# Projection from X's high half alone, and a Gram product 512 columns wide for both score kinds

### Which function is being tuned?

```python
def _L1_gnn_ref(h, causal_mask, W_lang, W_grav, W_V, W_O, gate_logit, log_sigma):
    z_l = jnp.einsum('bnd,ed->bne', h, W_lang)
    z_g = jnp.einsum('bnd,ed->bne', h, W_grav)
    v = jnp.einsum('bnd,ed->bne', h, W_V)
    zn = z_l / jnp.maximum(jnp.linalg.norm(z_l, axis=-1, keepdims=True), EPS)
    A_l = jnp.maximum(jnp.einsum('bnd,bmd->bnm', zn, zn), 0.0) * not_eye
    sq = jnp.sum(z_g * z_g, axis=-1, keepdims=True)
    d2 = jnp.maximum(sq + jnp.swapaxes(sq, -1, -2) - 2.0 * jnp.einsum('bnd,bmd->bnm', z_g, z_g), 0.0)
    A_g = jnp.exp(-d2 / (2.0 * sigma * sigma)) * not_eye
    K = w_l * _row_stochastic_causal(A_l, causal_mask) + (1.0 - w_l) * _row_stochastic_causal(A_g, causal_mask)
    return jnp.einsum('bnd,ed->bne', jnp.einsum('bnm,bmd->bnd', K, v), W_O)

x = _layernorm(x + _L0_gnn_ref(x, ...))      # attention over features
x = _layernorm(x + _L1_gnn_ref(x, adj, ...))
x = _layernorm(x + _L2_gnn_ref(x, adj, adj, bias))
x = _layernorm(x + _L3_gnn_ref(x, adj, ...)) # as _L1
```

### Which lines change?

The low half of X no longer enters the projection, whose weights are now half of S in both triangles for the high part; it enters the Gram product instead, doubled by two new ScalarE copies. The Gram product takes Z of both kinds as one moving operand of 512 columns. PSUM banks now hold one row tile of both kinds rather than one kind. The order of work in the slots changes with it on all engines.

```diff
-        ZH = [[cut(t, 4 * k, 4 * k + 2, nodes) for k in range(2)] for t in ZS]
-        ZL = [[cut(t, 4 * k + 2, 4 * k + 4, nodes) for k in range(2)] for t in ZS]
+        XL2 = [cut(t, 2, 4, nodes) for t in VS]
+        GRAM_BANK = (0, 1)
+        VALUE_BANK = (3, 2)
...
+        def both_kinds(s, lo, e):
+            return ZS[s][:, 2 * lo + e // 2::4, (e % 2) * nodes:(e % 2 + 1) * nodes]
...
-            def project_hi(s, j, l, kind, es):
-                wh, wl = w_hi[l]["lg"[kind]], w_lo[l]["lg"[kind]]
-                for e in es:
-                    cols = slice(e * P, (e + 1) * P)
-                    for d in range(e + 1):
-                        if kind == 0 and d == e and e % 2 == 0:
-                            pe.wait_ge(hth_ready[s], j * 4 + (2 * l + e // 2 + 1))
-                        top = diag_hi(wl, d) if d == e else wh[:, d, cols]
-                        mm(project_bank(s, kind, e), top, HTH[s][:, d, :], start=(d == 0 and e % 2 == 0), stop=False)
-                        mm(project_bank(s, kind, e), wl[:, d, cols], HTH[s][:, d, :], start=False, stop=False)
-            def project_lo(s, j, l, kind, es):
-                wh = w_hi[l]["lg"[kind]]
-                for e in es:
-                    cols = slice(e * P, (e + 1) * P)
-                    for d in range(FT):
-                        if kind == 0 and e == 0 and d % 2 == 0:
-                            pe.wait_ge(htl_ready[s], j * 4 + (2 * l + d // 2 + 1))
-                        last = mm(project_bank(s, kind, e), wh[:, d, cols], HTL[s][:, d, :], start=False,
-                                  stop=(e % 2 == 1 and d == FT - 1))
+            def project_terms(s, l, kind, e, lo, ds):
+                w = (w_hi, w_lo)[lo][l]["lg"[kind]]
+                for d in ds:
+                    last = mm(project_bank(s, kind, e), w[:, d, e * P:(e + 1) * P], HTH[s][:, d, :],
+                              start=(not lo and d == 0 and e % 2 == 0), stop=(lo == 1 and e % 2 == 1 and d == e))
+                return last
+            def project_first(s, j, l):
+                pe.wait_ge(hth_ready[s], j * 8 + (4 * l + 1))
+                for e in (0, 1):
+                    project_terms(s, l, 0, e, 0, (0, 1))
+                project_terms(s, l, 0, 0, 1, (0,))
+                pe.wait_ge(hth_ready[s], j * 8 + (4 * l + 2))
+                for e in (0, 1):
+                    project_terms(s, l, 0, e, 0, (2, 3))
+                project_terms(s, l, 0, 1, 1, (0, 1)).then_inc(z_done[s], 1)
+            def project(s, j, l, kind, part):
+                if kind == 1:
+                    pe.wait_ge(htl_ready[s], j * 4 + (2 * l + part + 1))
+                for e in (2 * part, 2 * part + 1):
+                    project_terms(s, l, kind, e, 0, range(FT))
+                    last = project_terms(s, l, kind, e, 1, range(e + 1))
                 last.then_inc(z_done[s], 1)
...
-            def gram(s, j, l, kind, part=(0, 1)):
-                if 0 in part:
-                    pe.wait_ge(zl_ready[s], j * 8 + (4 * l + 2 * kind + 1))
-                    pe.wait_ge(zh_ready[s], j * 8 + (4 * l + 2 * kind + 2))
-                bank = psum[s][:, (3, 1)[kind], :]
-                for y in [(ZH, ZL)[h][s][kind] for h in part]:
-                    for e in range(FT):
-                        if y is ZL[s][kind] and e == 2:
-                            pe.wait_ge(zl_ready[s], j * 8 + (4 * l + 2 * kind + 2))
-                        for n in range(NT):
-                            last = mm(halves(bank)[:, n, :], y[:, e, n * P:(n + 1) * P], HTH[s][:, e, :],
+            def gram(s, j, l, m, part):
+                pe.wait_ge(zl_ready[s], j * 8 + (4 * l + part + 3))
+                pe.wait_ge(hth_ready[s], j * 8 + (4 * l + part + 3))
+                bank, cols = halves(psum[s][:, GRAM_BANK[m], :]), slice(m * P, (m + 1) * P)
+                es = (2 * part, 2 * part + 1)
+                for x, lo in ((HTH, 0), (HTH, 1), (XL2, 0)):
+                    for e in es:
+                        last = mm(bank, x[s][:, e, cols], both_kinds(s, lo, e),
+                                  start=(x is HTH and lo == 0 and e == 0), stop=(x is XL2 and e == FT - 1))
...
-            def symmetrise(s, j, l, kind):
-                pe.wait_ge(gram_copied[s], j * 6 + (3 * l + 2 * kind + 1))
+            def symmetrise(s, j, l):
+                for kind in range(2):
+                    if kind:
+                        pe.wait_ge(gram_copied[s], j * 8 + (4 * l + 4))
+                    else:
+                        pe.wait_ge(gram_copied[s], j * 8 + (4 * l + 2))
... (middle slot, TensorE)
-                project_hi(s, js, l, 0, (0, 1, 2, 3))
-                project_lo(s, js, l, 0, (0, 1))
-                project_lo(s, js, l, 0, (2, 3))
-                project_hi(s, js, l, 1, (0, 1))
+                project_first(s, js, l)
+                project(s, js, l, 0, 1)
+                project(s, js, l, 1, 0)
                 transpose_k(r, jr, 0)
-                project_lo(s, js, l, 1, (0, 1))
+                project(s, js, l, 1, 1)
                 mix_values(r, jr, 0)
-                project_hi(s, js, l, 1, (2, 3))
-                project_lo(s, js, l, 1, (2, 3))
-                gram(s, js, l, 0)
-                gram(s, js, l, 1)
-                symmetrise(s, js, l, 0)
+                for part in range(2):
+                    for m in range(NT):
+                        gram(s, js, l, m, part)
                 layer2(r, jr)
                 values_head(s, l, 0)
-                symmetrise(s, js, l, 1)
                 values_tail(s, l, 0)
+                symmetrise(s, js, l)
                 values_head(s, l, 1)
                 transpose_x(r, jr, 1)
                 values_tail(s, l, 1)
... (seam slot, TensorE, from the Gram product on)
-                gram(s, js, l, 0, (0,))
-                    aggregate(r, jn, (0, 1), jr)
-                gram(s, js, l, 0, (1,))
-                    aggregate(r, jn, (2, 3))
-                    softmax_sums(r, jn)
-                gram(s, js, l, 1)
-                    sum_rows(r, jn)
-                symmetrise(s, js, l, 0)
+                gram(s, js, l, 0, 0)
+                gram(s, js, l, 1, 0)
+                aggregate(r, jn, (0, 1), jr)
+                gram(s, js, l, 0, 1)
+                aggregate(r, jn, (2, 3))
+                softmax_sums(r, jn)
+                gram(s, js, l, 1, 1)
+                sum_rows(r, jn)
                 values_head(s, l, 0)
                 values_tail(s, l, 0)
+                symmetrise(s, js, l)
                 values_head(s, l, 1)
+                transpose_x(r, jn, 0)
                 values_tail(s, l, 1)
-                    transpose_x(r, jn, 0)
-                symmetrise(s, js, l, 1)
... (ScalarE)
+            def double_xl(s, j, l):
+                for h in range(2):
+                    act.wait_ge(htl_ready[s], j * 4 + (2 * l + h + 1))
+                    run(VS[s][:, 2 + h, :], plain(XL[s][:, h, :]), scale=2.0).then_inc(hth_ready[s], 1)
+
+            def copy_gram(s, j, l, m):
+                act.wait_ge(gram_done[s], j * 4 + (2 * l + m + 1))
+                run(M[s][:, (1, 3)[m], :], psum[s][:, GRAM_BANK[m], :]).then_inc(gram_copied[s], 1)
+
+            def shift_gram(s, j, l):
                 act.wait_ge(half_ready[s], j * 2 + (l + 1))
-                for n in range(NT):
-                    run(halves(M[s][:, 3, :])[:, n, :], halves(psum[s][:, 1, :])[:, n, :], ACT.Identity,
-                        bias=rnq[s][:, 1, n:n + 1]).then_inc(gram_copied[s], 1)
+                for m in range(NT):
+                    g = halves(M[s][:, (1, 3)[m], :])[:, 1, :]
+                    run(g, g, ACT.Identity, bias=rnq[s][:, 1, m:m + 1]).then_inc(gram_copied[s], 1)
... (VectorE, seam slot)
+                square(s, js, l, 0, 1)
+                square(s, js, l, 0, 0)
+                sum_squares(r, jn)
+                scale_agg(r, jn)
+                square(s, js, l, 1, 1)
+                squares_g(s, js, l)
+                add_x(r, jn)
+                norm_stats(r, jn, 0)
+                norm_var(r, jn, 0)
+                square(s, js, l, 1, 0)
                 squares_l(s, js, l)
+                norm_shift(r, jn, 0)
+                normalise(r, jn, 0)
+                split_v(s, js, l, 0)
                 spread_l(s, js, l)
                 cosine_start(s, js, l)
```

More of the change, by code:

```diff
@@ L511, in symmetrise @@
-            def symmetrise(s, j, l, kind):
-                pe.wait_ge(gram_copied[s], j * 6 + (3 * l + 2 * kind + 1))
-                bank, half = halves(psum[s][:, (3, 1)[kind], :]), halves(M[s][:, (1, 3)[kind], :])
-                for n in range(NT):
[L516 to L519, removed]
+            def project_terms(s, l, kind, e, lo, ds):
[4 more added lines that the diff above has]
+                return last
@@ new lines, in symmetrise @@
+            def symmetrise(s, j, l):
[4 more added lines that the diff above has]
```

(98 more changed lines are left out.)

163 lines of the change are left out of this document (59 added, 104 removed).

### What did one profiled run look like?

One profiled execution on the slowest core, in us unless ns is written; L12 is line 12 of the kernel. 1 busy time (PEld: TensorE's weight loads), 2 busy tenths in 40 slices (PEclk: granted clock), 3 DMA queues, 4 the chain that ended last, 5 costly groups with the idle time before them and its releaser, 6 DMA issues.

```text
span 2000.7 us, 33983 instructions
## 1 busy us (share of the span) xinstructions
PE 1970.4 (98%) x13052; PEld 1784.7 (89%) x13052; DVE 1646.4 (82%) x4367; ACT 1083.4 (54%) x2060; POOL 149.6 (7%) x199
## 2 busy tenths in 40 slices
PE   7999999999999999999999999999999999999998
PEld 6889899989989999898989989999998988989997
DVE  5678878888888888888888888888878888887886
ACT  5555546455554655546455554655546455554643
POOL 0000010100001000010100001000010100001001
PEclk9999999999999999999999999999999999999999
DMA  4100010010101000010000001001010000001000
GB/s 148 53 11 12 1 43 1 12 32 12 32 1 43 1 12 33 1 43 1 29 16 11 33 1 43 1 11 33 7 37 1 33 11 12 32 1 43 1 11 32
DMA packets 23666, 44.65 MB, mean 22 GB/s; under 512 B 2640, under 2 KB 2896, under 8 KB 23504
## 3 DMA queue, kind: packets, MB, share of 16 engines
q1 hardware_dynamic: 23504, 42.48, 6.3%
HBM read 25.70 MB, written 16.78 MB: 21 GB/s over the span
## 4 chain that ended last, share of the span: by engine, by line
PE 89%; DVE 4%; ACT 4%; issue 2%; DMA 0%; SPq 0%; POOLq 0%; POOL 0%; DVEq 0%; ACTq 0%
PE psum L505 12%; PE psum L490 12%; PE psum L341 11%; PE psum L480 7%; PE psum L479 7%; PE psum L349 7%; PE psum L431 6%; PE psum L345 5%; PE psum L538 5%; PE psum L532 4%; PE psum L531 4%; PE psum L435 3%; PE psum L517 2%; ACT full L717 2%; PE psum L581 1%
## 5 line engine op out<-in xcount | busy, mean ns | idle before, releaser
L1028 DVE TENSOR_TENSOR zs<-psum,zs 128x512 fp32r<-128x512 f32 (+1 forms) x456 | 265.5, 610 | 82.2 <-ACT zs L717 82.2
L717 ACT ACTIVATE zs<-psum 128x512 fp32r<-128x512 f32 (+1 forms) x456 | 233.7, 535 | 158.3 <-PE psum L490 102.0
L505 PE MATMUL psum<-xs,zs 128*128 128x256 f32 x2048 | 268.2, 284 | 0.0
L505 PEld LDWEIGHTS psum<-xs,zs 128*128 128x128 f32 x2048 | 256.1, 191 | 2.4
L717 ACT ACTIVATE vs<-psum 128x512 fp32r<-128x512 f32 x128 | 77.1, 602 | 282.0 <-PE psum L538 279.5
L349 PE MATMUL psum<-ident,full 128*128 128x128 f32 x1348 | 191.8, 274 | 5.1 <-DMA full<-in_L_gnn_wk_dram 5.0
L349 PEld LDWEIGHTS psum<-ident,full 128*128 128x128 f32 x1348 | 154.2, 141 | 31.4 <-DVE full L1122 11.1
L431 PE MATMUL psum<-vs,zs 128*128 128x512 f32 x512 | 141.9, 399 | 1.6 <-ACT vs L717 1.6
L341 PE MATMUL psum<-vs,zs 128*128 128x512 f32 x512 | 138.0, 391 | 1.1 <-DVE vs L1028 1.1
L1104 DVE BATCH_NORM_STATS2 stats<-full 128x6 f32<-128x512 f32 x192 | 129.9, 691 | 4.4
L1516 POOL TENSOR_TENSOR rnq<-sq_l,minus_half 128x2 f32<-128x2 f32 x64 | 60.1, 938 | 891.3 <-DVE sq_l L1256 891.3
(11 more groups left out here) (209 smaller groups left out, 5062.6 us busy)
## 6 DMA issues: line engine op xcount, KB each, us to landing
full<-in_x_dram SPq DMA_DIRECT2D x32, 512.0 KB, 3.6
out_dram<-full SPq DMA_DIRECT2D x31, 512.0 KB, 2.9
full<-in_L_gnn_W_lang_dram SPq DMA_DIRECT2D x2, 1024.0 KB, 5.3
full<-in_L_gnn_W_grav_dram SPq DMA_DIRECT2D x2, 1024.0 KB, 6.9
full<-in_L_gnn_W_O_dram SPq DMA_DIRECT2D x2, 1024.0 KB, 5.5
full<-in_L_gnn_W_V_dram SPq DMA_DIRECT2D x2, 1024.0 KB, 5.1
out_dram<-full SPq DMA_DIRECT2D x2, 256.0 KB, 2.0
full<-in_adj_dram SPq DMA_DIRECT2D x1, 256.0 KB, 2.6
```

The lines of the kernel that those rows point to most:

```text
L505: last = mm(halves(bank)[:, n, :], y[:, e, n * P:(n + 1) * P], HTH[s][:, e, :], start=(y is ZH[s][kind] and e == 0 and n == 0), stop=(y is ...
L717: return nc.scalar.activation(dst, src, func, **kw)
L1028: return tt(dst, src, plain(hi), ALU.subtract)
```

### What were the times without the change?

| what | before |
|---|---|
| median of three timed runs | 2003.62 us |
| span of the profiled execution (its own time was not listed beside the three) | 2000.7 us |
| TensorE matmul (PE) | 1970.4 us, 98%, 13052 instructions |
| TensorE weight load (PEld) | 1784.7 us, 89% |
| VectorE (DVE) | 1646.4 us, 82%, 4367 instructions |
| ScalarE (ACT) | 1083.4 us, 54%, 2060 instructions |
| GpSimd (POOL) | 149.6 us, 7% |
| PE's share of the chain that ended last | 89% |

### Did it help?

The edit hardly moved the run time (+0.19%).

The changed kernel takes 2006.88 us (median of 16 runs, 2005.8 to 2008.65) against 2003.28 us for the kernel before beside it: the ratio is 1.0019, with a 95% interval of 1.0012 to 1.0027. It is slower by 0.2%, where 1963 us were forecast. The profiled execution took 2007.79 us, its span is 2005.9 us.

A forecast was written before the change was run, and what follows sets the result against it. The prediction took TensorE to bound the kernel. From 2003.6 us it subtracted 50 us for matmuls and added 10 us for new waits in seam slots, giving 1963 us, range 1940 to 1990 us.

The forecast's parts named there:

- The matmul term: TensorE's projection and Gram product: matmuls go from 12.5 to 11.7 us per slot, 0.8 us less, 50 us in 64 slots.
- the term for new waits: Seam slots: the new order can only add TensorE waits, charged at 0.3 us for each of 32, some 10 us.
- a matmul taken out shortens the end: Whole kernel: TensorE is busy 30.7 to 31.0 of 31 us, so removal pays unless a wait takes its place.
- The strongest way to the other side: Seam's chain of scaling, norm and diagonal sums ends 2 us late in 32 slots: 64 us, 2018 us; slower 0.07.
- has room: ScalarE, with 14.7 to 19.2 us of work in 31 us slots, can take two copies more per slot.
- The placing of the transposes before the last third of the value product: Seam slot, called the tight place: X's transposes move ahead of these matmuls; covered by the 0.3 us charge per slot.

### Why was the prediction wrong?

**The main cause.** In each of 31 seam slots (those that also carry the attention layer of the next graph) two waits of TensorE opened: 0.85 us ahead of the transposes of the newly normalised X, and 0.86 us ahead of the k rows, the transposes for the attention layer's key terms. They cost 26.2 us each, 52 us in all, and ate the 50 us that the matmuls gave, so that the kernel took 2006.88 us against 2003.28. In these two stretches of the slot the time is set by chains of work on VectorE, ScalarE and GpSimd, and the new order made both chains longer.

**The matmul term was right.** Forecast: 0.8 us less in a slot, from starts 0.120 us (256 columns) and 0.228 us (512) apart, 50 us in all. A middle slot fell from 25.92 to 25.15 us. A seam slot's work for TensorE, without its waits, fell by 0.6 us, and some of what a wait costs is not in the listed idle time. The width alone is worth 0.3 us in a slot: with the Gram product cut into 256-column matmuls the kernel took 2024.35 us in place of 2006.88. In the words of the Trainium skill (Perfetto Trace Analysis, Matmuls), "larger matmuls are more efficient than smaller matmuls, when possible"; this agrees.

**The step that failed** is the term for new waits, put as "I charge 0.3 us for each of 32 seam slots, some 10 us". It measured 1.7 us in each of 31, 52 us. No row gave the 0.3 us. Behind it stood the sentence that a matmul taken out shortens the end, since TensorE is busy for 30.7 to 31.0 of 31 us. That share told that TensorE hardly waited, not by how much the others were ahead of it. The trace of before had that number, and it wasn't read:

```profile
1042.81 0.54 DVE L1122 TENSOR_SCALAR full<-full,mv,rstd 128x512 f32<-128x512 f32 x1
...
1043.40 1.09 PE L349 MATMUL psum<-ident,full 128*128 128x128 f32 x8
...
1019.01 0.22 DVE L1175 COPY full<-qmax_col 128x128 f32<-128x128 f32 x1
...
1019.75 1.15 PE L349 MATMUL psum<-ident,full 128*128 128x128 f32 x9
```

The normalisation (L1122) ended at 1043.35, and the transposes that need it started at 1043.40: VectorE was 0.05 us ahead. The last piece for the k rows (L1175) ended at 1019.23, and TensorE came at 1019.75, 0.5 us later. So even with the chains untouched the two stretches could have come at most some 0.55 us earlier, 17 us in 31 slots (an estimate from these four lines). The chains did not stay untouched: the way from the row sums (four transposes with the softmax's sums) to X's transposes grew from 6.45 to 6.99 us, and that from there to the k rows from 10.22 to 10.43 us, although TensorE had 0.3 and 0.4 us less to do in them.

The direct test: four matmuls more (0.91 us) in each seam slot, ahead of X's transposes, left the time at 2006.93 us; the same four in each middle slot gave 2036.61 us. TensorE was the busiest engine in both. The Trainium skill (Perfetto Trace Analysis, Identifying Performance Opportunities) advises to improve "the most-contended engine"; that held in the middle slots, and not in this stretch of the seam slot. For the stretch up to the k rows the evidence is another run: with nothing changed but the order of ScalarE's copies it fell by 0.54 us, and the kernel by 15 us.

**What lengthened the chains.** Three things, all of order and none of load.

- *ScalarE's queue.* The change put two 512-column copies of Z ahead of the four copies of adj X that the k rows need. Before the change ScalarE makes two copies of the kernel mix and then the adj X copies (L717), and VectorE then reads for the k rows (L1172):

```profile
1015.80 0.91 ACT L717 ACTIVATE full<-full,mix 128x256 f32<-128x256 f32 x2 [1.80 <-DVE full L1298]
...
1016.62 1.18 ACT L717 ACTIVATE zs<-psum 128x256 fp32r<-128x256 f32 x4
...
1018.29 0.16 DVE L1172 COPY qk<-psum 128x8 f32<-128x8 f32 x1
```

  and after it, with the Z copies and the adj X copies in one group of six:

```profile
1016.72 0.91 ACT L704 ACTIVATE full<-full,mix 128x256 f32<-128x256 f32 x2 [1.81 <-DVE full L1283]
...
1017.54 2.16 ACT L704 ACTIVATE zs<-psum 128x512 fp32r<-128x512 f32 x6
...
1019.73 0.17 DVE L1159 COPY qk<-psum 128x8 f32<-128x8 f32 x1
```

  From the start of the mix copies to VectorE's first read for the k rows it is 2.49 us before and 3.01 us after. With ScalarE's order put back alone the kernel took 1991.54 us, 15 us less. The Trainium skill (TensorE: Matmul & The Clock Gate, Architectural detail) calls the queues of ScalarE and VectorE "strict FIFO"; the trace agrees, in that the six copies run back to back and VectorE's read comes later. It wasn't the added work: with the two doubling copies left out the time was 2006.74 us, unchanged.

- *VectorE's diagonal sum* of the second row tile and its two small products (0.45 us together) came into the chain from row sums to transposes. Moved under GpSimd's power (0.7 us) they left it, and the way came back to 6.50 us. That run also put the value product's last third ahead of the transposes again, but this alone left the way at 7.0 us. The 0.5 us paid only when VectorE's start of the cosine kernel kept its place: with that moved too the kernel took 2006.68 us; with the symmetrisation split in two, so that it could stay, 1992.18 us.

- *The value product's last third*, four matmuls, now stands behind X's transposes and so in the chain to the k rows: ScalarE copies that product before it copies the next X. VectorE's work on the next X started 3.08 us after X's transposes before (1046.48) and 3.21 us after (1048.28). This is the smallest of the three: with the last third put ahead again alone, the stretch fell by 0.18 us and the kernel took 2003.42 us, 3.5 us less.

The first two repairs together gave 1975.33 us, and with ScalarE's copy of the next X also ahead of its last copy of the value product 1972.69 us. The seam slot is then 33.7 us, against 33.8 before the change and 34.8 with it.

**The strongest way to the other side** was named rightly in kind (the chain of scaling, norm and diagonal sums ends late in each seam slot, 2018 us for 2 us each) and called unlikely. Its wait measured 0.85 us, and it is one half of the loss. The other half, ScalarE's order ahead of the k rows, wasn't seen at all: the text only said that ScalarE "has room", which was true and beside the point. The placing of the transposes before the last third of the value product, which the forecast suspected, was worth 3.5 us.

**What stays open.** The two waits are of one size, but how the loss divides between too little room and longer chains was not run apart. The fastest version has a wait of its own of 11.8 us, which came with the split symmetrisation and wasn't tried further. The stretches from the k rows to the row sums grew by 0.14 us together where the counts of matmuls promised 0.17 us less (62 narrow ones before, 15 narrow and 24 wide ones after, at the costs above). In the trace 0.24 us of it lie in the nine transposes of the k rows, which take 1.14 us in place of 0.90 up to the next group; why, no run shows.

### What carries over to other kernels?

A full engine tells who waits least, not how far the others are ahead. Before work is taken from it, read at each of its waits the end of the release and the start of the waiter; that difference, stretch by stretch, is the most that the removal can bring there. When in-order engines hand work back and forth, place each new or moved instruction by the chain it lengthens and not by the engine's load. And test with a filler: matmuls added to a stretch show within one run whether the stretch is TensorE's.

### What did the runs show of the hardware?

Nothing in the speed of the instructions surprised: 256- and 512-column matmuls of both kernels start 0.12 and 0.23 us apart at a granted clock of 1.00 in the stretches shown. GpSimd's power on a 128x2 tile took 0.70 us in the chain, longer than VectorE's normalisation of a 128x512 tile (0.54 us), so that a tiny operation sets part of a layer norm's pace. What had not been expected is how readily time moves on: with the diagonal sums moved and the cosine start behind them, 0.5 us gained in one stretch were lost in those behind it, and the kernel took 2006.68 against 2006.88 us. That the two amounts cancel so closely is chance.
